# A recurrent, expert and sampling chain: loops written out, one program for three stages, other places for prologue products and transposes

### What does this kernel compute?

```python
def L0(x):   # gated scan; conv has 16 taps, drawn from cond
    conv = conv_b + sum(x_pad[:, k:k + L, :] * conv_w[k, 0] for k in range(K))
    proj = conv @ Wp + bp
    B_t, C_t = softplus(proj[..., :N]), tanh(proj[..., N:])
    u = x @ Ws + bs
    state = decay * state + dt * b_t * u_t      # over time
    return (c_t * state) @ Wo + bo
def L1(x):   # LSTM over 512 steps, 16 sequences at once
    a = x_t @ Wx + b + prev_h @ Wh
    i, f, o = sigmoid(...); g = tanh(...)
    next_c = f * prev_c + i * g
    next_h = o * tanh(next_c)
def L2(x):   # 16 experts chosen by a hash of the token, 512 rows each
    e_idx = token_ids * HASH_PRIME % E
    h = square(relu(einsum('ecd,edf->ecf', expert_in, w_key)))
    expert_out = einsum('ecf,efd->ecd', h, w_value)
    return sigmoid(xr @ w_recept.T) * expert_out[slot]
def L3(x):   # threshold from a cumulative sum of exponentials
    ...
    return x * (abs(x) >= gathered)
for layer in (L0, L1, L2, L3):
    x = x + layer(x)
```

### What was edited?

All five engine programs of the three stages are joined into one block, so that no barrier stands between stages; waits on semaphores are put where the barriers had ordered things. The hardware loops over tiles and experts become Python loops. In the prologue the first half of tile 1's projection is issued earlier, and tile 2's products are issued inside the first step. The stores that zero the expert input buffer wait for the window of tile 3. The next expert's transposes go behind blocks 1, 3, 5 and 7 where they went behind 3, 4, 5 and 6. The diff is shown with changes of indentation left out.

```diff
+class Programs:
+    def __init__(self, sync, gpsimd, tensor, scalar, vector):
...
+        with nc.Block() as block:
+            @block.sync
+            def _(sp):
+                recur.sync(sp)
+                experts.sync(sp)
+                finish.sync(sp)
...
     def tiles(eng, body):
-        for n in range(ENDS):
-            body(n, n // 2, n % 4, 4)
-        with eng.Fori(1, (NLT - 2 * ENDS) // LOT + 1) as lot:
-            for i in range(LOT):
-                body(LOT * lot - (LOT - ENDS) + i, ..., i % 4, 4)
-        for n in range(NLT - ENDS, NLT):
+        for n in range(NLT):
             body(n, n // 2, n % 4, min(4, NLT - 1 - n))
...
-    with nc.Block() as block:
-        @block.sync
-        def _(sp):
+    def sync(sp):
...
             pool.wait_ge(s["wh_landed"], 16)
+            for q in range(2):
+                pool.wait_ge(s["window_landed"][q], 16 * 3)
             for z in range(0, E * CAP, ZROWS * P):
                 pool.dma_start(rows_d[z:z + ZROWS * P, :]..., zeros)
...
                 outputs(0, q)
+            project(1, 0)
             for q in range(2):
                 inputs(1, q)
             convolve1(3)
-            for q in range(2):
-                project(1, q)
+            project(1, 1)
...
                 input_products(0, 0, q)
-            for q in range(2):
-                inputs(2, q)
-            project(2, 0)
...
                         input_products(n + 1, (four + 1) % 2, st)
+                    if n == 0 and st == 0:
+                        for q in range(2):
+                            inputs(2, q)
+                        project(2, 0)
...
-    TURN_FROM = 3
+    TURN_AT = (1, 3, 5, 7)
...
     def experts(eng, body):
-        for e in range(2):
-            body(e, e)
-        with eng.Fori(1, E // 2 - 1) as pair:
-            for par in range(2):
-                body(2 * pair + par, par)
-        for e in range(E - 2, E):
+        for e in range(E):
             body(e, e % 2)
...
# expert stage: sync, then gpsimd
-                    for i in range(2):
-                        sp.wait_ge(first.x2_stored[i], 16 * NLT // 2)
...
+            for i in range(2):
+                pool.wait_ge(first.x2_stored[i], 16 * NLT // 2)
             nc.gpsimd.tensor_scalar(halo, keep["cond"], 2.0, None, ALU.mult)
...
# tensor
-                    if f >= TURN_FROM and f < TURN_FROM + KD and not is_last(e):
-                        turn(e + 1, 1 - par, f - TURN_FROM)
+                    if f in TURN_AT and not is_last(e):
+                        turn(e + 1, 1 - par, TURN_AT.index(f))
...
# scalar, at the end of the expert stage
+            act.wait_ge(s["xr_stored"], 16 * E)
...
# vector
-                    if f > TURN_FROM and f <= TURN_FROM + KD and not is_last(e):
-                        split_x(e + 1, 1 - par, f - TURN_FROM - 1)
+                    if f - 1 in TURN_AT and not is_last(e):
+                        split_x(e + 1, 1 - par, TURN_AT.index(f - 1))
                 if not is_last(e):
+                    split_x(e + 1, 1 - par, KD - 1)
                     first.low_wk(dve, e + 1)
...
+            dve.wait_ge(s["xr_stored"], 16 * E)
```

More of the change, by code:

```diff
@@ L73, in __call__ @@
         return self.nc.alloc_sbuf_tensor_at(f"buf{self.made}", [P, *shape], dt, offset=self.base + self.last)[:]
+class Programs:
+    def __init__(self, sync, gpsimd, tensor, scalar, vector):
+        self.sync, self.gpsimd, self.tensor, self.scalar, self.vector = sync, gpsimd, tensor, scalar, vector
 def build(nc, ins, out):
@@ new lines, in sync, with load_center, load_window, tile @@
+    def sync(sp):
+        def load_center(m):
+            if later(m, 1):
+                sp.wait_ge(s["x1_ready"], 2 * m)
+                sp.sem_inc(s["sp_passed"], 1)
+            sp.dma_start(center, ins["xB"][:, :, bass.ds(m * LTILE, LTILE)]).then_inc(s["center_landed"], 16)
+        def load_window(m, q):
+            sp.wait_ge(s["conv_done"], CONVS * (m - 2) + CONVS // 2 * (q + 1))
+            sp.sem_inc(s["sp_passed"], 1)
+            sp.wait_ge(s["u_part"], q + 1 if isinstance(m, int) and m == 2 else 2 * (m - 1) + q + 1)
+            sp.sem_inc(s["sp_passed"], 1)
+            sp.dma_start(window[:, two(q), :], x_dram[:, two(q), bass.ds(m * LTILE - HALO, WIN)])\
+                .then_inc(s["window_landed"][q], 16)
+        sp.dma_start(cond, ins["condT"]).then_inc(s["cond_landed"], 16)
+        for q in range(2):
+            sp.dma_start(window[:, two(q), HALO:], x_dram[:, two(q), 0:LTILE]).then_inc(s["window_landed"][q], 16)
+        for q in range(2):
+            sp.dma_start(window1[:, two(q), :], x_dram[:, two(q), LTILE - HALO:2 * LTILE])\
+                .then_inc(s["window1_landed"][q], 16)
+        load_center(0)
+        for q in range(2):
+            load_window(2, q)
+        for m in range(1, 3):
+            load_center(m)
+        for q in range(2):
+            load_window(3, q)
+        sp.wait_ge(s["steps"], 13)
+        sp.dma_start(slot_d.rearrange("(p i) -> p i", p=P), slot_i).then_inc(s["slots_stored"], 16)
+        sp.wait_ge(s["slots_stored"], 16)
+        src = slot_d.rearrange("(b c t) -> b t c", b=B, t=STEPS)
+        for b in range(B):
+            sp.dma_start(slot[b * STEPS:(b + 1) * STEPS, :], src[b], allow_slow_non_contiguous=True)\
+                .then_inc(s["slots_landed"], 16)
+        sp.dma_start(place, slot_d.rearrange("(c p) -> p c", p=P), allow_slow_non_contiguous=True)\
+            .then_inc(s["slots_landed"], 16)
+        def tile(n, pair, four, ahead):
+            if later(n, 1):
+                sp.wait_ge(s["x2_done"], 2 * n)
+                sp.sem_inc(s["sp_passed"], 1)
+                sp.dma_start(x2_d.rearrange("p c b t -> p (c b) t")[:, :, bass.ds((n - 1) * LSTEPS, LSTEPS)],
+                             stream[four - 1].rearrange("p c b t -> p (c b) t")[:, :, 1:])\
+                    .then_inc(first.x2_stored[(four + 1) % 2], 16)
+            if ahead >= 4:
+                load_window(n + 4, 0)
+            if ahead >= 3:
+                load_center(n + 3)
+            if ahead >= 4:
+                load_window(n + 4, 1)
+        tiles(sp, tile)
+        sp.wait_ge(s["xw_summed"], NBLK * NLT)
+        first.load_wk(sp, ins, 0)
+        sp.wait_ge(s["pre_ready"][0], LSTEPS * (NLT - 1))
+        sp.wait_ge(s["pre_ready"][1], LSTEPS * (NLT - 1))
+        first.load_wv(sp, ins, 0)
+        sp.wait_ge(s["x2_done"], 2 * NLT)
+        sp.dma_start(x2_d.rearrange("p c b t -> p (c b) t")[:, :, (NLT - 1) * LSTEPS:],
+                     stream[3].rearrange("p c b t -> p (c b) t")[:, :, 1:])\
+            .then_inc(first.x2_stored[1], 16)
+        sp.wait_ge(s["scattered"], 16 * 2 * NLT)
+        first.load_rows(sp, rows_d, 0, 0)
@@ new lines, in gpsimd, with scatter, scatter_last, tile @@
+    def gpsimd(pool):
+        g = nc.gpsimd
+        g.memset(window[:, :, 0:HALO], 0.0).then_inc(s["window_zeroed"], 1)
+        g.memset(ident, 0.0).then_inc(s["consts"], 1)
+        g.memset(before, 0.0).then_inc(s["consts"], 1)
+        g.memset(segment, 1.0).then_inc(s["consts"], 1)
+        g.iota(expert_no, pattern=[[1, E], [0, SEG]], base=0, channel_multiplier=0,
+               allow_small_or_imprecise_dtypes=True).then_inc(s["consts"], 1)
+        g.iota(slot_base, pattern=[[CAP, E], [0, SEG]], base=-1 - E * CAP, channel_multiplier=0,
+               allow_small_or_imprecise_dtypes=True).then_inc(s["consts"], 1)
+        pool.wait_ge(s["consts"], 5)
+        g.affine_select(out=ident, in_=ident, compare_op=ALU.not_equal, fill=1.0, base=0,
+                        pattern=[[-1, P]], channel_multiplier=1).then_inc(s["consts"], 1)
+        g.affine_select(out=before, in_=before, compare_op=ALU.is_ge, fill=1.0, base=0,
+                        pattern=[[-1, P]], channel_multiplier=1).then_inc(s["consts"], 1)
+        g.memset(segment[:, :, 0:1], 0.0).then_inc(s["consts"], 1)
+        for hf in range(2):
+            g.memset(cell[hf], 0.0).then_inc(s["bufs_zeroed"], 1)
+        g.memset(state, 0.0).then_inc(s["bufs_zeroed"], 1)
+        g.memset(decays, 1.0).then_inc(s["bufs_zeroed"], 1)
+        pool.wait_ge(s["bufs_zeroed"], 4)
+        g.memset(decays[:, :, 0:1], 0.0).then_inc(s["bufs_zeroed"], 1)
+        pool.wait_ge(s["cond_landed"], 16)
+        for hf in range(2):
+            g.tensor_scalar(hist[:, two(hf), at_step(LSTEPS - 1)], cond[:, two(hf), :], 2.0, None, ALU.mult)\
+                .then_inc(s["h_ready"][hf], 1)
+        g.memset(zeros, 0.0).then_inc(s["zeros_made"], 1)
+        def scatter(m, u):
+            r = 2 * m + u
+            if later(m, 1) or u:
+                pool.wait_ge(s["scattered"], 16 * r)
+                pool.sem_inc(s["pool_passed"], 1)
+            g.tensor_copy(index, slot[:, r:r + 1] if isinstance(r, int) else slot[:, bass.ds(r, 1)])\
+                .then_inc(s["index_ready"], 1)
+            pool.wait_ge(s["index_ready"], r + 1)
+            pool.wait_ge(s["rows_ready"], r + 1)
```

(246 more changed lines are left out.)

1711 lines of the change are left out of this document (695 added, 1016 removed).

### What did one profiled run look like?

How to read it: one execution, slowest core, us unless ns; L and a number is a source line. 1 busy time by engine, 2 the same in 40 slices (tenths; PEclk the granted TensorE clock), 3 DMA queues, 4 the chain that set the end, 5 groups by cost and what they waited for, 6 DMA issues and landing times. The chain is left out here.

```text
span 4038.5 us, 112515 instructions
## 1 busy us (share of the span) xinstructions
PE 3852.3 (95%) x44162; PEld 2550.8 (63%) x44162; DVE 3071.3 (76%) x9981; ACT 1747.6 (43%) x5452; POOL 297.4 (7%) x345
## 2 busy tenths in 40 slices
PE   7999999999999999999999999999879999999996
PEld 5566666666656666665666666666547777778543
DVE  8788888888878888887888888875555555555598
ACT  5344444443444444433444444444334444444465
POOL 2000000000000000000000000000000000000353
PEclk9999999999999999999999999999989999999998
DMA  5411111112111111121111111110134455545674
GB/s 212 120 28 28 28 36 28 33 30 38 28 28 28 35 28 28 33 39 30 28 28 28 35 28 33 31 27 12 59 99 169 170 185 189 176 166 190 216 263 154
DMA packets 421707, 317.36 MB, mean 79 GB/s; under 512 B 298217, under 2 KB 331497, under 8 KB 418132
## 3 DMA queue, kind: packets, MB, share of 16 engines
q1 hardware_dynamic: 399488, 234.57, 22.4%
q0 software_dynamic: 17696, 66.79, 4.2%
q10 hardware_dynamic: 4020, 9.10, 0.6%
HBM read 210.03 MB, written 100.70 MB: 77 GB/s over the span
## 5 line engine op out<-in xcount | busy, mean ns | idle before, releaser
L470 PE MATMUL bank<-buf,buf 128*16 128x256 f32 x32768 | 1873.0, 380 | 76.1 <-DVE buf L854 64.0
L470 PEld LDWEIGHTS bank<-buf,buf 128*16 128x16 f32 x32768 | 905.9, 97 | 885.6 <-DVE buf L854 98.7
L993 PE MATMUL bank<-buf,buf 128*128 128x256 f32 (+1 forms) x3072 | 1039.3, 338 | 2.7 <-DVE buf L1309 1.5
L994 PE MATMUL bank<-buf,buf 128*128 128x256 f32 (+1 forms) x3072 | 980.6, 319 | 0.0
L995 PE MATMUL bank<-buf,buf 128*128 128x256 f32 (+1 forms) x3072 | 980.4, 319 | 0.0
L731 DVE SCALAR_TENSOR_TENSOR buf<-buf,buf,buf 128x256 f32<-128x256 f32 x1860 | 846.6, 481 | 1.6 <-issue 1.6
L832 DVE STREAM_TRANSPOSE buf<-bank 128x256 f32<-128x256 f32 x1024 | 458.4, 448 | 398.8 <-PE bank L470 351.7
L683 ACT ACTIVATE buf<-buf 128x96 f32<-128x96 f32 x1024 | 290.5, 284 | 1061.1 <-DVE buf L837 1060.5
L993 PEld LDWEIGHTS bank<-buf,buf 128*128 128x128 f32 x3072 | 581.0, 189 | 255.6 <-issue 211.7
L995 PEld LDWEIGHTS bank<-buf,buf 128*128 128x128 f32 x3072 | 582.9, 190 | 44.3
L994 PEld LDWEIGHTS bank<-buf,buf 128*128 128x128 f32 x3072 | 583.7, 190 | 41.3
(11 more groups left out here) (155 smaller groups left out, 2980.9 us busy)
## 6 DMA issues: line engine op xcount, KB each, us to landing
buf<-in_wk SPq DMA_DIRECT2D x16, 2048.0 KB, 10.8
buf<-in_wv SPq DMA_DIRECT2D x16, 2048.0 KB, 9.3
buf<-x_scratch SPq DMA_DIRECT2D x32, 1024.0 KB, 7.7
buf<-in_xT SPq DMA_DIRECT2D x62, 496.0 KB, 3.9
buf<-in_xB SPq DMA_DIRECT2D x32, 512.0 KB, 3.7
expert_in_scratch<-buf POOLq DMA_DIRECT2D x16, 1024.0 KB, 23.8
x_scratch<-buf SPq DMA_DIRECT2D x32, 512.0 KB, 9.6
buf<-expert_in_scratch SPq DMA_DIRECT2D x16, 1024.0 KB, 12.5
```

The lines of the kernel that those rows point to most:

```text
L470: last = mm(gate_ps[hf][32 * j:32 * j + B, 0:HCOLS], hist[:, k, at_step(slot_at)], wh[:, k, j * GCOLS + hf * HCOLS:j * GCOLS + (hf + 1) * ...
L993: nc.tensor.matmul(out, left[0], right[0], start=first, stop=False)
L994: nc.tensor.matmul(out, left[0], right[1], start=False, stop=False)
```

### How fast was the old version?

| quantity | value |
|---|---|
| median of three runs | 4044.42 us (4043.54 to 4046.9) |
| the profiled execution's own time | 4040.18 us |
| its span | 4038.5 us |
| TensorE busy | 3852.3 us, 95% |
| VectorE busy | 3071.3 us, 76% |
| ScalarE busy | 1747.6 us, 43% |
| GpSimd busy | 297.4 us, 7% |
| instructions | 112515 |
| instruction fetch over the DMA queues | 5.57 MB and 1.34 MB |
| load of one expert's rows, 1 MB, issue to landing | 12.5 us median |

### Did it help?

The kernel now needs 1.3% less time.

| | before | changed |
|---|---|---|
| median | 4045.66 us | 3990.59 us |
| range, four runs each | 4043.54 to 4046.97 | 3988.76 to 3992.18 |
| ratio | 1 | 0.9866, 95% interval 0.9851 to 0.9881 |
| span of the profiled execution | 4038.5 us | 3987.0 us |
| TensorE busy | 3852.3 us | 3840.0 us |

A forecast was written before the change was run, and what follows sets the result against it. The prediction took TensorE, busy for 95% of the span, to bound almost all of the kernel. Its terms, 14 + 17 + 2 + 6 + 7 = 46 us, took 4044.4 to about 3998 us, range 3985 to 4013.

The forecast's parts named there:

- Loop returns: Recurrence: about 100 matmuls missing at each of two returns to the loop's start, so writing the loop out gives 14 us.
- Transposes: Experts: with transposes two blocks apart the bank is free each time, 17 us of 20.3 us, the first expert's waits staying.
- Seams: Without barriers, 2 us off the 12.6 us wait before the first expert and 6 us off 6.6 before the last stage.
- Prologue: Earlier projection, tile 2's products off the path before the first step, zero stores not delaying tile 3's window: 7 us.
- both shorten the same path: Prologue: tile 1's earlier projection (VectorE waits 4.2 us) and moving tile 2's products shorten one path; part of 7 us.
- The way to a slower kernel: Later zero stores hold up the recurrence, straight code is fetched late, 2 us each over 24 tiles: about 4060 us.

### Why was the prediction right in the sum and wrong in a step?

The forecast was 3998 us, 46 us saved, with a range of 3985 to 4013; 3990.59 us was measured, 55 us less by the medians and 51.5 by the traces, in which the parts below are read. The kernel became faster mainly because TensorE, which is busy for 95% of the span, no longer waits for a transpose bank in the expert stage (23.6 us of 51.5) and no longer stands at two returns of the hardware loop over tiles (14.2 us). The prologue and the two seams between the stages make up the rest.

- **Loop returns, 14 us forecast.** Right. The figure came from about 100 matmuls missing in each of two windows of 80 us. The tiles behind the two returns, 12 and 20, fell from 96.4 and 96.7 us to 89.5 and 89.4, 14.2 us together. With the hardware loops put back the kernel took 13.9 us more (16.3 by the span); with a loop of half the length and five returns instead of two it took 33.7 us more, 6.7 us a return. What the forecast did not take apart is that a return is about 5 us of waiting on TensorE and VectorE, and that the rest, up to 2.7 us, comes where TensorE's clock falls, which fell to 1.2 GHz at eight of the nine returns in the three kernels that have them; the ninth cost 5.2 us. The returns of the loop over experts cost nothing that can be seen: an expert takes the 46.1 us with them that it also takes in runs without.
- **Transposes, 17 us forecast.** The mechanism, a bank that VectorE had not emptied when TensorE wanted it again, was right; the term was sized too small. It is 23 us, 15 experts at 1.53 us each (47.54 to 46.01), and the remaining 0.6 of the 23.6 us fits a clock that is back at full speed earlier in the first expert. With the transposes put back alone the kernel took 4011.32 us, 20.7 us more (22.3 by the span), and its experts 47.58 us. The forecast deducted from the 20.3 us of recorded waits a part for the first expert that keeps waiting; that part measured 1.0 us. And the recorded waits are less than the loss: 19.3 us of them went, while TensorE's busy time in this stretch fell by another 4.2 us, from 745.4 to 741.2. Why it counts as busy for longer when it has to wait is not shown. Most of the miss in the sum is here.
- **Seams, 2 us forecast at the barrier ahead of the experts and 6 us at the one ahead of the last stage.** They gave 1.6 and 4.6 us, and 1.2 us more behind the second. The first barrier's wait of 12.6 us was almost all the expert rows' way out to memory and back, 11.0 us of which remain. At the second one the forecast took the 6.6 us for the barrier's alone. 2.0 us of them remain, for the gathered rows. This was made up in part by the clock, which fell in the gap of 6.6 us and does not in that of 2.0. With both barriers put back the kernel took 8.2 us more (10.1 by the span).
- **Prologue, 7 us forecast.** The size came near, 6.1 us, but by luck, for the step "both shorten the same path" failed. It said that the earlier projection and the products moved off the path ahead of the first step would bring the gain. They do make the first step begin 4.4 us earlier, and VectorE then waits 4.7 us inside it for the window of tile 3 (its input rows), whose load is asked for only when the moved products have read the window of tile 2. With the products put back where they were the kernel took 3990.86 us, the same, and the prologue was 1.4 us longer. What gains is the one wait that holds the stores of zeros back until that window has landed. With the products in their old place it alone takes 4.7 us of the 6.1 off the prologue (192.2 to 187.5 us). Without it, and the products moved, the kernel took 3999.23 us, 8.6 us more, with a wait of 13.1 us for the window and a prologue 10.1 us longer. The forecast named that part last, as a helper.
- **The way to a slower kernel.** It was to come from zero stores that hold up the third tile and from straight code that is fetched late. It did not come. The zero stores, issued from 104.5 us on where they began at 78 us, delay no tile: tiles 1 to 3 take 89.4 to 89.6 us each in both kernels. And the straight code, if it is fetched late at all, delays nothing: a tile costs 89.5 us in the loop and outside it.

### What carries over to other kernels?

Where a producer fills two buffers in turn and the consumer empties one only behind other work, look at the distance between two uses of the same buffer against that delay; here spacing the same four groups over the whole phase cost nothing and took away all but 1.0 us of 20.3 us of waits. When work is moved off a path, look for what its end triggers: here it was the load that the next step needed, and with the zero stores still early the move made the prologue 4.0 us longer. A barrier's wait in a profile is not its price: put in its place the time at which the data behind it land. Here a wait of 12.6 us gave back 1.6 us, and one of 6.6 us gave back 4.6. When a gap on TensorE goes, look at the granted clock behind it too.

### What did the runs show of the hardware?

- A return of a hardware loop around four or eight tiles cost 5.2 to 7.9 us on a path that crosses TensorE and VectorE at every step, with half as much code as well as with all of it. 5.2 us was the one return of these at which the granted clock stayed at 1.00; it fell to the level of 1.2 GHz at the others. A return of a loop whose code was mostly not fetched again cost nothing.
- In an idle time of 6.6 us on TensorE the granted clock fell to the level of 1.2 GHz, and the next 16 transposes took 3.65 us; behind 2.0 us of idle time they took 1.94 us at 2.4 GHz. So a gap can cost more than its length: in the two kernels with this gap the stretch behind it was 1.2 and 2.7 us longer.
- 16 MB of stores, issued within 9 us, turned the time from the request of tile 3's window to its first use from 3.65 us into 12 us.
